# x's two row tiles are loaded behind K/V chunks 2 and 4, with new step orders on every engine

## The diff under test

LOADS moves x's first tile from behind raw chunk 0 to behind chunk 2, and its second from behind chunk 3 to behind chunk 4. The low parts are divided anew: GpSimd now has those of chunks 2, 4, 8, 12, 13, 17, 18, 20, 21 and 23, VectorE the rest. Chunk 8 is Wq's first. TensorE's dummies between K/V chunks become 4 and 15 instead of 20, K/V chunks 1 and 2 come ahead of x's first transposes, and some Q, scores and attend steps change places. No step's work is changed.

```diff
--- before.py
+++ after.py
@@ -38,7 +38,7 @@
 RAW_CHUNKS = (
     ("kvx", 0, 0, KVX), ("kvx", 1, 0, KVX), ("kvx", 2, 0, KVX), ("kvx", 3, 0, KVX), ("kvx", 4, 0, KVX),
     ("kvx", 5, 0, KVX), ("kvx", 6, 0, KVX), ("kvx", 7, 0, KVX), ("wq", 0), ("wq", 1), ("wq", 2), ("wo", 0),
-    ("wq", 3), ("wo", 1), ("wq", 4), ("wq", 5), ("wo", 2), ("wq", 6), ("wq", 7), ("wo", 3), ("wo", 4),
+    ("wq", 3), ("wq", 4), ("wo", 1), ("wq", 5), ("wo", 2), ("wo", 3), ("wq", 6), ("wq", 7), ("wo", 4),
     ("wo", 5), ("wo", 6), ("wo", 7),
 )
 RAW = 7
@@ -57,64 +57,64 @@
 C16 = UQ // HD
 
 LOADS = (
-    ("raw", 0), ("x", 0), ("raw", 1), ("raw", 2), ("raw", 3), ("x", 1), ("raw", 4), ("raw", 5), ("raw", 6),
-    ("raw", 7), ("raw", 8), ("raw", 9), ("const", 0), ("raw", 10), ("raw", 11), ("raw", 12), ("raw", 13),
+    ("raw", 0), ("raw", 1), ("raw", 2), ("x", 0), ("raw", 3), ("raw", 4), ("x", 1), ("raw", 5), ("raw", 6),
+    ("raw", 7), ("raw", 8), ("raw", 9), ("raw", 10), ("const", 0), ("raw", 11), ("raw", 12), ("raw", 13),
     ("raw", 14), ("raw", 15), ("raw", 16), ("raw", 17), ("raw", 18), ("raw", 19), ("bo", 0), ("raw", 20),
     ("raw", 21), ("raw", 22), ("raw", 23),
 )
 
 POOL_STEPS = (
-    ("inv_std", 0), ("split_lo", 3), ("inv_std", 1), ("split_lo", 6), ("split_lo", 13), ("split_lo", 14),
-    ("split_lo", 15), ("split_lo", 17), ("split_lo", 18), ("split_lo", 19), ("add_bo", 0), ("split_lo", 20),
-    ("split_lo", 22), ("split_lo", 23), ("add_bo", 1), ("load_ffn",), ("inv_std", 2), ("inv_std", 3),
+    ("split_lo", 2), ("inv_std", 0), ("split_lo", 4), ("inv_std", 1), ("split_lo", 8), ("split_lo", 12),
+    ("split_lo", 13), ("split_lo", 17), ("split_lo", 18), ("add_bo", 0), ("split_lo", 20), ("add_bo", 1),
+    ("split_lo", 21), ("split_lo", 23), ("load_ffn",), ("inv_std", 2), ("inv_std", 3),
 )
 
 ACT_STEPS = (
-    ("split_hi", 0), ("split_hi", 1), ("split_hi", 2), ("xt_out", 0, 0), ("split_hi", 3), ("xt_out", 0, 1),
-    ("split_hi", 4), ("split_hi", 5), ("split_hi", 6), ("xt_out", 1, 0), ("split_hi", 7), ("xt_out", 1, 1),
-    ("split_hi", 8), ("split_hi", 9), ("split_hi", 10), ("k_out", 0), ("split_hi", 11), ("k_out", 1),
-    ("q_out", 0), ("split_hi", 12), ("q_out", 1), ("split_hi", 13), ("split_hi", 14), ("q_out", 2),
-    ("q_out", 3), ("exps", 0, 0), ("exps", 0, 1), ("split_hi", 15), ("split_hi", 16), ("split_hi", 17),
-    ("q_out", 4), ("split_hi", 18), ("q_out", 5), ("exps", 1, 0), ("exps", 1, 1), ("y_out", 0),
-    ("split_hi", 19), ("split_hi", 20), ("split_hi", 21), ("q_out", 6), ("q_out", 7), ("exps", 2, 0),
-    ("exps", 2, 1), ("y_out", 1), ("split_hi", 22), ("split_hi", 23), ("exps", 3, 0), ("exps", 3, 1),
+    ("split_hi", 0), ("split_hi", 1), ("split_hi", 2), ("split_hi", 3), ("split_hi", 4), ("xt_out", 0, 0),
+    ("xt_out", 0, 1), ("split_hi", 5), ("split_hi", 6), ("split_hi", 7), ("split_hi", 8), ("xt_out", 1, 0),
+    ("xt_out", 1, 1), ("split_hi", 9), ("k_out", 0), ("k_out", 1), ("split_hi", 10), ("q_out", 0),
+    ("split_hi", 11), ("split_hi", 12), ("q_out", 1), ("split_hi", 13), ("split_hi", 14), ("split_hi", 15),
+    ("split_hi", 16), ("q_out", 2), ("q_out", 3), ("exps", 0, 0), ("exps", 0, 1), ("split_hi", 17),
+    ("split_hi", 18), ("split_hi", 19), ("q_out", 4), ("q_out", 5), ("exps", 1, 0), ("exps", 1, 1),
+    ("y_out", 0), ("split_hi", 20), ("q_out", 6), ("split_hi", 21), ("split_hi", 22), ("q_out", 7),
+    ("exps", 2, 0), ("exps", 2, 1), ("y_out", 1), ("split_hi", 23), ("exps", 3, 0), ("exps", 3, 1),
     ("y_out", 2), ("y_out", 3), ("scale_ffn",), ("x2t_out", 0, 0), ("x2t_out", 0, 1), ("x2t_out", 1, 0),
     ("x2t_out", 1, 1),
 )
 
 DVE_STEPS = (
-    ("make_masks",), ("split_lo", 0), ("x_stats", 0), ("x_norm", 0), ("split_lo", 1), ("split_lo", 2),
-    ("xt_out", 0, 0), ("x_stats", 1), ("xt_out", 0, 1), ("split_lo", 4), ("x_norm", 1), ("split_lo", 5),
-    ("xt_out", 1, 0), ("split_lo", 7), ("xt_out", 1, 1), ("split_lo", 8), ("v_out", 0), ("v_out", 1),
-    ("split_lo", 9), ("split_lo", 10), ("split_lo", 11), ("split_lo", 12), ("make_scale",), ("key_max", 0, 0),
-    ("key_max", 0, 1), ("spread_max", 0), ("key_max", 1, 0), ("key_max", 1, 1), ("totals", 0),
-    ("spread_max", 1), ("inverse", 0), ("y_norm", 0), ("split_lo", 16), ("y_lo", 0), ("key_max", 2, 0),
-    ("key_max", 2, 1), ("totals", 1), ("spread_max", 2), ("inverse", 1), ("y_norm", 1), ("split_lo", 21),
-    ("y_lo", 1), ("key_max", 3, 0), ("key_max", 3, 1), ("totals", 2), ("x2_add", 0), ("spread_max", 3),
-    ("inverse", 2), ("x2_add", 1), ("y_norm", 2), ("x2_add", 2), ("y_lo", 2), ("totals", 3), ("inverse", 3),
+    ("make_masks",), ("split_lo", 0), ("split_lo", 1), ("x_stats", 0), ("x_norm", 0), ("split_lo", 3),
+    ("x_stats", 1), ("xt_out", 0, 0), ("split_lo", 5), ("x_norm", 1), ("split_lo", 6), ("split_lo", 7),
+    ("xt_out", 0, 1), ("xt_out", 1, 0), ("xt_out", 1, 1), ("v_out", 0), ("split_lo", 9), ("split_lo", 10),
+    ("split_lo", 11), ("v_out", 1), ("make_scale",), ("key_max", 0, 0), ("key_max", 0, 1), ("spread_max", 0),
+    ("split_lo", 14), ("split_lo", 15), ("split_lo", 16), ("key_max", 1, 0), ("totals", 0), ("key_max", 1, 1),
+    ("spread_max", 1), ("inverse", 0), ("y_norm", 0), ("split_lo", 19), ("y_lo", 0), ("key_max", 2, 0),
+    ("key_max", 2, 1), ("totals", 1), ("spread_max", 2), ("inverse", 1), ("y_norm", 1), ("split_lo", 22),
+    ("y_lo", 1), ("key_max", 3, 0), ("totals", 2), ("key_max", 3, 1), ("x2_add", 0), ("spread_max", 3),
+    ("x2_add", 1), ("inverse", 2), ("y_norm", 2), ("x2_add", 2), ("y_lo", 2), ("totals", 3), ("inverse", 3),
     ("y_norm", 3), ("y_lo", 3), ("x2_add", 3), ("x2_add", 4), ("x2_stats", 0, 0), ("x2_add", 5),
     ("x2_stats", 0, 1), ("x2_var", 0), ("x2_norm", 0), ("x2_add", 6), ("x2_stats", 1, 0), ("x2t_out", 0, 0),
-    ("x2t_out", 0, 1), ("x2_add", 7), ("x2_stats", 1, 1), ("x2_var", 1), ("x2_norm", 1), ("x2t_out", 1, 0),
-    ("x2t_out", 1, 1), ("ffn_out", 0, 0), ("ffn_out", 0, 1), ("ffn_out", 1, 0), ("ffn_out", 1, 1),
+    ("x2_add", 7), ("x2t_out", 0, 1), ("x2_stats", 1, 1), ("x2_var", 1), ("x2_norm", 1), ("ffn_out", 0, 0),
+    ("x2t_out", 1, 0), ("ffn_out", 0, 1), ("x2t_out", 1, 1), ("ffn_out", 1, 0), ("ffn_out", 1, 1),
     ("ffn_out", 1, 2),
 )
 
 PE_STEPS = (
-    ("kv_chunk", 0), ("keep_warm", 20), ("transpose_x", 0, 0), ("transpose_x", 0, 1), ("kv_chunk", 1),
-    ("kv_chunk", 2), ("kv_chunk", 3), ("kv_chunk", 4), ("transpose_x", 1, 0), ("transpose_x", 1, 1),
-    ("kv_chunk", 5), ("kv_chunk", 6), ("kv_chunk", 7), ("q_head", 0, 0, 8), ("q_head", 1, 0, 8),
-    ("q_head", 2, 0, 3), ("scores", 0), ("q_head", 2, 3, 8), ("q_head", 3, 0, 3), ("turn_max", 0),
-    ("q_head", 3, 3, 8), ("add_max", 0), ("q_head", 4, 0, 6), ("scores", 1), ("attend", 0, 0),
-    ("attend", 0, 1), ("q_head", 4, 6, 8), ("q_head", 5, 0, 3), ("turn_max", 1), ("q_head", 5, 3, 8),
-    ("add_max", 1), ("q_head", 6, 0, 4), ("attend", 1, 0), ("scores", 2), ("attend", 1, 1),
-    ("q_head", 6, 4, 8), ("q_head", 7, 0, 3), ("turn_max", 2), ("q_head", 7, 3, 8), ("add_max", 2),
-    ("project", 0, 0, 2), ("attend", 2, 0), ("scores", 3), ("attend", 2, 1), ("project", 0, 2, 4),
-    ("project", 1, 0, 2), ("turn_max", 3), ("project", 1, 2, 4), ("project", 2, 0, 1), ("add_max", 3),
-    ("project", 2, 1, 4), ("attend", 3, 0), ("attend", 3, 1), ("project", 3, 0, 4), ("project", 4, 0, 4),
-    ("project", 5, 0, 4), ("project", 6, 0, 4), ("project", 7, 0, 2), ("transpose_x2", 0, 0),
-    ("transpose_x2", 0, 1), ("project", 7, 2, 4), ("ffn", 0, 0, 0, 8), ("ffn", 0, 1, 0, 2),
-    ("transpose_x2", 1, 0), ("transpose_x2", 1, 1), ("ffn", 0, 1, 2, 8), ("ffn", 1, 0, 0, 8),
-    ("ffn", 1, 1, 0, 8), ("ffn", 1, 2, 0, 8),
+    ("kv_chunk", 0), ("keep_warm", 4), ("kv_chunk", 1), ("keep_warm", 15), ("kv_chunk", 2), ("transpose_x", 0, 0),
+    ("transpose_x", 0, 1), ("kv_chunk", 3), ("kv_chunk", 4), ("kv_chunk", 5), ("transpose_x", 1, 0),
+    ("kv_chunk", 6), ("transpose_x", 1, 1), ("kv_chunk", 7), ("q_head", 0, 0, 8), ("q_head", 1, 0, 8),
+    ("q_head", 2, 0, 4), ("scores", 0), ("q_head", 2, 4, 8), ("q_head", 3, 0, 4), ("turn_max", 0),
+    ("q_head", 3, 4, 8), ("q_head", 4, 0, 1), ("add_max", 0), ("q_head", 4, 1, 4), ("attend", 0, 0),
+    ("scores", 1), ("attend", 0, 1), ("q_head", 4, 4, 8), ("q_head", 5, 0, 3), ("turn_max", 1),
+    ("q_head", 5, 3, 8), ("add_max", 1), ("q_head", 6, 0, 6), ("scores", 2), ("attend", 1, 0),
+    ("attend", 1, 1), ("q_head", 6, 6, 8), ("q_head", 7, 0, 3), ("turn_max", 2), ("q_head", 7, 3, 8),
+    ("add_max", 2), ("project", 0, 0, 2), ("attend", 2, 0), ("scores", 3), ("attend", 2, 1),
+    ("project", 0, 2, 4), ("project", 1, 0, 2), ("turn_max", 3), ("project", 1, 2, 4), ("project", 2, 0, 1),
+    ("add_max", 3), ("project", 2, 1, 4), ("attend", 3, 0), ("attend", 3, 1), ("project", 3, 0, 4),
+    ("project", 4, 0, 4), ("project", 5, 0, 4), ("project", 6, 0, 4), ("project", 7, 0, 2),
+    ("transpose_x2", 0, 0), ("transpose_x2", 0, 1), ("project", 7, 2, 4), ("ffn", 0, 0, 0, 8),
```

(2 more changed lines are left out.)

## The computation

```python
Q = layernorm(x) @ Wq + bq        # x (16, 128, 1024)
K = ctx @ Wk + bk                 # (16, 128, 256)
V = ctx @ Wv + bv
w = softmax(Q @ K.T / sqrt(32))   # per head
x = x + (w @ V) @ Wo + bo
h = layernorm(x)
h = concat(h[..., :819], -4 * h[..., 819:])
out = x + scale * (h @ ffn_kernel)
```

## Where the time went without the edit

| | |
|---|---|
| median of 2 runs | 105.43 us (105.3 to 105.57) |
| profiled execution, its own time | 105.53 us |
| its span, slowest core | 103.7 us |
| TensorE busy | 98.6 us (95%) |
| VectorE busy | 66.9 us (65%) |
| ScalarE busy | 43.9 us (42%) |
| GpSimd busy | 34.4 us (33%) |
| granted TensorE clock, all cores | 1.0 |
| bytes read from HBM | 14.29 MB |

### Its profile

How to read it: one execution, slowest core, us unless ns; L and a number is a source line. 1 busy time by engine, 2 the same in 40 slices (tenths; PEclk the granted TensorE clock), 3 DMA queues, 4 the chain that set the end, 5 groups by cost and what they waited for, 6 DMA issues and landing times.

```text
span 103.7 us, 1870 instructions; the slowest of 8 cores (102.7 to 103.7 us)
## 1 busy us (share of the span) xinstructions
PE 98.6 (95%) x751; PEld 78.3 (76%) x751; DVE 66.9 (65%) x111; ACT 43.9 (42%) x57; POOL 34.4 (33%) x30
## 2 busy tenths in 40 slices
PE   4999987999999999999999999999999999999990
PEld 4999877999998987697598568666878884464470
DVE  1136969598944730979797979877754689354221
ACT  4303646597745159458951970090234030040000
POOL 5002072700007902994399369950000200200000
DMA  3999999999999988060140000008950000003223
GB/s 105 257 252 291 296 272 344 343 333 346 363 311 327 324 229 316 6 209 3 38 164 3 6 0 0 0 0 262 403 150 0 0 0 0 0 0 106 103 101 101
DMA packets 5800, 16.51 MB, mean 159 GB/s; under 512 B 544, under 2 KB 928, under 8 KB 5792
## 3 DMA queue, kind: packets, MB, share of 16 engines
q1 hardware_dynamic: 4752, 14.29, 43.0%
q0 software_dynamic: 1040, 2.10, 6.6%
HBM read 14.29 MB, written 1.05 MB: 148 GB/s over the span
## 4 chain that ended last, share of the span: by engine, by line
PE 81%; DMA 11%; DVE 3%; SPq 2%; issue 0%
PE s_all L740 13%; PE bank_a L642 12%; PE bank_a L709 11%; PE bank_b L642 11%; DMA x_s<-x 11%; PE bank_b L709 11%; PE bank_y L690 6%; PE s_all L660 4%; PE s_all L601 3%; PE s_all L613 3%; PE bank_d L693 2%; PE s_all L676 2%; SPq L288 2%; DVE st L428 1%; PE bank_a L740 1%; DVE kvx_s L264 1%
## 5 line engine op out<-in xcount | busy, mean ns | idle before, releaser
L264 POOL TENSOR_TENSOR wo_s<-raw,wo_s 128x1024 fp32r<-128x1024 f32 x5 | 11.9, 2395 | 16.6 <-ACT wo_s L344 16.6
L466 DVE TRANSPOSE_TENSOR_REDUCE block_max<-s_all 128x32 f32<-128x1024 f32 x8 | 9.5, 1228 | 7.5 <-PE s_all L660 7.5
L740 PE MATMUL s_all<-ffn_s,xnt 128*128 128x512 f16 (+1 forms) x64 | 13.3, 366 | 0.0
L642 PEld LDWEIGHTS bank_a<-xt,wq_s 128*128 128x128 f32 x96 | 11.9, 190 | 1.6 <-issue 1.6
L642 PE MATMUL bank_a<-xt,wq_s 128*128 128x256 f32 x96 | 13.1, 288 | 0.0
L709 PE MATMUL bank_a<-wo_s,y_s 128*128 128x512 f32 x48 | 12.5, 400 | 0.0
L642 PE MATMUL bank_b<-xt,wq_s 128*128 128x256 f32 x96 | 12.5, 285 | 0.0
L709 PE MATMUL bank_b<-wo_s,y_s 128*128 128x512 f32 x48 | 12.1, 396 | 0.0
L642 PEld LDWEIGHTS bank_b<-xt,wq_s 128*128 128x128 f32 x96 | 12.0, 191 | 0.0
L314 POOL TENSOR_TENSOR rstd<-ve,minus_half 128x1 f32<-128x1 f32 x4 | 2.2, 554 | 27.2 <-DVE ve L435 27.2
L740 PEld LDWEIGHTS s_all<-ffn_s,xnt 128*128 128x128 f16 x64 | 6.2, 98 | 6.6 <-issue 0.3
(11 more groups left out here) (83 smaller groups left out, 143.5 us busy)
## 6 DMA issues: line engine op xcount, KB each, us to landing
raw<-wq SPq DMA_DIRECT2D x8, 512.0 KB, 7.6
raw<-wo SPq DMA_DIRECT2D x8, 512.0 KB, 6.5
raw<-kvx SPq DMA_DIRECT2D x8, 384.0 KB, 10.7
ffn_s<-ffn_w POOLq DMA_DIRECT2D x1, 2048.0 KB, 9.3
x_s<-x SPq DMA_DIRECT2D x2, 512.0 KB, 8.8
out<-x_s SPq DMA_DIRECT2D x3, 256.0 KB, 2.2
bo_s<-bo SPq DMA_DIRECT2D x1, 512.0 KB, 8.9
out<-x_s SPq DMA_DIRECT2D x1, 192.0 KB, 2.0
```

Source lines behind the costliest of these rows:

```text
L264: engine.tensor_tensor(raw_part(i, LO), raw_whole(i), raw_part(i, HI).bitcast(F32), ALU.subtract).then_inc(done, 1)
L466: dve.tensor_reduce(block_max[:, 2 * h:2 * h + 2, HI, :], s_all[:, 2 * h:2 * h + 2, :].rearrange("p u (c s) -> p u c s", s=HD), AX, ALU.ma ...
L642: last = pe.matmul(q_bank[m % 2][:, 0:TOK], wq_s[m % WQN][:, w_part, k, :], xt[:, k, x_part, :], start=k == 0 and (w_part, x_part) == TERM ...
L740: last = pe.matmul(ffn_bank[b][i][:, 0:c1 - c0], xnt[b][:, part, k, :], ffn_s[:, k, c0:c1], start=k == 0 and part == HI, stop=k == KC - 1 ...
```

## Timing with the edit

Run time went up by 0.89%.

The changed kernel takes 106.21 us (median; 105.28 for the kernel before, timed with it): 1.0089 times the time before, 95% interval 1.007 to 1.0109, about 0.9 us slower. In a later round of timings the ratio was 1.0058 (1.0028 to 1.0088). Executions in which a die ran at a lower clock, or that took over 1.5% more than the same kernel's fastest, are left out of all ratios.

What follows compares the result with a forecast made beforehand. TensorE was taken to bound the kernel; a possible gain of about 1.0 us before the Q heads was mostly lost to waits, leaving their start near 24.29 and later stages full: 105.1 us, range 104.2 to 106.3.

Steps and rivals of the forecast that it cites:

- What bounds the kernel: Whole kernel: TensorE, busy for all of its 35.80 us from 24.2 to 60; mainly the Q heads' start at 24.29 can move.
- the reordered scores and attends: Later stages: new waits around them, with the late GpSimd part, could add 1 to 2 us, to 107.0; slower by over 2%: 0.05 to 0.06.
- x's first transposes at 14.3: Before the Q heads: x's first transposes move from 10.82 to about 10.92 + 3.34 = 14.3.
- A possible gain of 1.0 us: Q heads' start: could come at 23.2, about 1.0 us earlier, from the TensorE work left after 14.3.
- 0.88 + 7.2 + 0.88 = 8.96 us: TensorE work left from 14.3 to the Q heads: x 0's transposes, five chunks, x 1's transposes.
- Most of that is lost again: Before the Q heads: most of the 1.0 us is lost, as low parts already held TensorE up by 0.57 at 17.57.
- The two waits come to about the old start of 24.29: Before the Q heads: VectorE's work behind x's second tile (24.1) and GpSimd's first Wq low part (24.3); half a microsecond's gain possible.
- The late GpSimd part of Wq's first head: Before the Q heads: Wq's first low part takes GpSimd 2.39 us instead of 1.22 and is ready near 24.3.

## Looking back

### Why the prediction was wrong

The forecast was 105.1 us, no change or slightly faster; the kernel took 106.21 against 105.28, 0.9 us more.

- **What bounds the kernel: right.** TensorE is full from the first Q head on. That part took 76.96 us on the mean before and 77.04 after, so the reordered scores and attends, named as a risk, cost 0.08 us.
- **x's first transposes at 14.3: right within 0.3 on the slowest core.** They start at 14.01 there, and at 13.51 on the mean (10.53 before).
- **A possible gain of 1.0 us, from 0.88 + 7.2 + 0.88 = 8.96 us of TensorE work behind x's first transposes: too short a sum.** Where nothing waits, that work took 9.2 to 9.4 us on each core, as a chunk that follows a break or transposes takes 1.5 us and not 1.44. The tile came 2.98 us later, and TensorE had 2.73 us less to do behind it: the move alone costs 0.25 us. A gain could come only from the 0.71 us (mean of the cores) for which TensorE was idle in this stretch before.
- **Most of that is lost again: right in kind, too small.** All of it was lost, and more: TensorE's idle time went from 0.71 to 0.86 us instead of vanishing. This is the main cause: x's first transposes come 3.0 us later, only 2.7 us of work stands no longer behind them, and the waits stay, since K/V chunks 5 to 7, x's second tile and Wq's first head still land behind the same bytes. Two kernels show it, with the changed step orders untouched: both take x's second tile out of their way, don't await it and leave out half of Wq's first low part. With the tile loaded behind chunk 12, idle time fell to 0.18 us and the Q heads started at 23.02 instead of 24.00 to 24.20. With the tile behind chunk 8, over nine executions, the mean of the cores' spans was 0.11 us under the kernel before, where the changed kernel is 0.67 over it and the same kernel with the tile in its place 0.49. Neither is shown to be a faster kernel: the second took 1.0042 times the time before, as single cores came late, and of the first one execution took 104.81 us and three others at full clock 106.55 to 106.99. No run moved the first tile alone, so the split between its move and the waits rests on the traces.
- **The step that failed: "The two waits come to about the old start of 24.29".** From 14.3 to the estimated 24.1 to 24.3 are 9.8 to 10.0 us, so the waits were put at 0.8 to 1.0 us on top of the 8.96. On the slowest core the stretch took 11.01 us (11.60 in a second profile), 2.1 (2.6) us on top, and the Q heads started at 25.02 (25.05). On the mean of the cores it took 10.49 (10.57), 1.5 to 1.6 on top. That the estimate hit the mean start, 24.00 and 24.20, is luck: on the mean the transposes came 0.8 us earlier than 14.3 and the stretch was 0.6 longer. And such a start is no draw: 24.29 was the slowest of eight cores before, whose mean was 23.61.
- **The slowest core, not foreseen.** In one profile VectorE's low part of chunk 3 began 0.08 us after GpSimd's of chunk 4, took 2.57 us instead of 0.95, and TensorE waited 1.39 us for it; the sum had nothing for this. In the second profile no such part was stretched, and the slowest core, as late as the other, waited 1.2 us for GpSimd's part of Wq's first head. Having GpSimd wait for VectorE removed the stretch on all cores and gained nothing (ratio 1.0094 against 1.0089), as TensorE then waited 0.2 to 0.4 us for chunk 4 on all of them. So these waits decide which core is last in an execution. They aren't the whole loss: the mean of the cores' spans rose by 0.67 us and the slowest by 0.71.
- **The late GpSimd part of Wq's first head: right as one of two gates, ready near 24.3.** It was ready at 24.26 on the slowest core. Moved alone into the kernel before it costs over 1 us (1.0103), 0.7 to 0.9 of it as a wait on every core. In the changed kernel three of eight cores waited for it, 0.3 to 0.7 us, and 0.4 to 1.2 in the second profile. Cutting it to an eighth took 0.15 us (plus or minus 0.11) off the mean of the cores' spans; on the kernel's time, 1.0051 beside 1.0058, no difference can be told. How the rest divides between chunk 5, chunk 7 and x's tile, which come due within some tenths of each other, stays open.

### What to carry to other kernels

Moving a load back and work forward by about the same time is a trade, not a gain: write down the arrival that moves, the work that no longer stands behind it, and the idle time that must vanish, each on its own, and take the idle time from the trace. With many cores the time is that of the slowest: compare means with means and slowest with slowest, and use the spans of all cores in all executions, which showed 0.67 us with an uncertainty of 0.11 here. A long operation on the slower engine is harmless only while its input comes early; look at the new order for the chunk whose low part TensorE needs next.

### What the runs showed of the hardware

Two subtractions from SBUF on VectorE and GpSimd did not run side by side. In the changed kernel GpSimd's instruction ran from 13.79 to 15.63; VectorE's, begun at 13.87, ended at 16.44, that is 0.81 us after GpSimd's end, where it takes 0.95 alone. Where VectorE was first GpSimd's took 2.31 instead of 1.83, as on core 1:

```profile
13.25 0.95 DVE L264 TENSOR_TENSOR kvx_s<-raw,kvx_s 128x768 fp32r<-128x768 f32 x1
...
13.60 2.31 POOL L264 TENSOR_TENSOR kvx_s<-raw,kvx_s 128x768 fp32r<-128x768 f32 x1 [1.11 <-ACT kvx_s L344]
```

The Trainium skill, "SBUF — State Buffer", section "Who interferes with whom", says that a VectorE instruction with two SBUF inputs contends with a GpSimd instruction that reads SBUF, and "Issue order, not op shape, decides who blocks"; the trace agrees in both orders.

GpSimd's low part of a 128x1024 chunk took 2.39 us on 1.22 of VectorE, 1.96 times. The Trainium skill, "GPSIMD Engine Reference", section "Elementwise — side-by-side cycle accounting", gives 1.96 for a two-input fp32 add of 2048 elements; the trace agrees.

Such a block can come with a lower clock of TensorE on top. With x's second tile not awaited, core 1 had the same collision; timeline and windows:

```profile
14.10 2.11 POOL L264 TENSOR_TENSOR kvx_s<-raw,kvx_s 128x768 fp32r<-128x768 f32 x1 [0.41 <-ACT kvx_s L353]
14.45 2.58 DVE L264 TENSOR_TENSOR kvx_s<-raw,kvx_s 128x768 fp32r<-128x768 f32 x1
...
17.08 1.38 PE L610 MATMUL s_all<-kvx_s 128*128 128x256 f32 x6 [1.40 <-DVE kvx_s L264]
```

```profile
core 1: us, PE busy (x) PEld busy (x) DVE busy (x) ACT busy (x) POOL busy (x), PEclk, DMA share, GB/s
...
16.00:18.00 2.00, 0.92 (x5) 0.92 (x6) 2.00 (x3) 1.90 (x3) 0.21 (x1) 0.86 0.97 284
18.00:20.00 2.00, 2.00 (x12) 2.00 (x11) 1.93 (x5) 0.89 (x2) 0.56 (x1) 0.50 0.82 267
...
22.00:24.00 2.00, 2.00 (x19) 2.00 (x18) 2.00 (x2) 0.37 (x1) 0.86 (x1) 1.00 0.92 322
```

TensorE was idle for 1.1 us before x's transposes and 1.4 before chunk 3, and the granted clock then fell to 0.50 from 18 to 20 us (1.2 instead of 2.4 GHz) although TensorE was busy again. From x's first transposes to the first Q head TensorE was busy for 10.88 us on this core and for 9.62 to 9.86 on the other seven: the lower clock cost over 1 us. The Q heads started at 26.88, where 23.7 was the mean of the six cores that had no collision. Core 5 of the same execution had the same collision and the same wait of 1.39 us, kept its clock at 1.00, and started them at 26.13. In the changed kernel's profile, too, a wait of 1.39 us left the clock at 1.00. With x's second tile loaded behind chunk 3, one core fell to 0.50 (20 to 22 us) after a wait of 1.98 us, and another waited 2.02 us and stayed at 1.00.
